# The last pair's attention and the last MLPs on TensorE: an order written out for the end of the kernel

## The chip, the cores and the metric

One core of one Trainium2 chip. The metric is the device time of one execution in microseconds (us), as the median of three executions. Times inside the trace count from the first instruction of the profiled execution. PE is TensorE (PEld its weight loads), ACT is ScalarE, DVE is VectorE, POOL is GpSimd, SP is SyncE.

## What is computed

Four transformer layers on x (8 sequences of 128 tokens, width 128), all in fp32. Each layer is self attention, cross attention on a small context, and an MLP, each with its own norm ahead and a residual after it. The end of the last layer, cut to what matters here:

```python
q = _heads(h2 @ W_q); k = _heads(ctx @ W_k); v = _heads(ctx @ W_v)   # 16 heads of 8 columns
out = _attend(q, k, v)                                               # softmax(q k^T / sqrt(8)) v
x = x + (out @ W_out + b_out)
h3 = _modulate(_ln(x), sh_mlp, sc_mlp)
hidden = jax.nn.gelu(h3 @ W_fc1 + b_fc1, approximate=True)           # 128 -> 512
x = x + (hidden @ W_fc2 + b_fc2)                                     # 512 -> 128
```

## The kernel before, in words

The 8 sequences go as 4 pairs of two. A pair in one of the 12 sublayers (4 layers, each self attention, cross attention, MLP) is an item, numbered `sublayer * 4 + pair`, so the last cross attention is items 40 to 43 and the last MLP items 44 to 47. Item 43 (`LAST_ITEM`) is the last attention item, and the MLP of its pair, item 47, can only follow it.

An attention item is cut into four quads of 4 heads, and each quad has a slot n, 0 to 127 (`LAST` is 127). All engines walk the same loop over slots, `for n in range(START, END)` with END = SLOTS + 8 = 136, and in every slot do what the functions `..._at(n)` name. For the narrow heads of the last layer a quad's work is spread like this: slot n: `scores` (L1244) on PE, then the row maximum (`take_top`, L1076) and the subtraction (`shift`, L1083) on DVE, of which ACT takes the last quarter (`shift_last`, L840). Slot n + 1: `turn` (L1314), 16 transposes of the shifted scores, then `exponents` (L851) on ACT, two halves. Slot n + 2, for the odd quads only: `apply_probs8` (L1299) multiplies the probabilities of two quads with the values. It has for each sequence and each of the two quads (its loop v) 4 matmuls of 32 output rows, and the second quad is added onto the first in PSUM. Each fp32 matmul stands in the trace as two weight loads and two matmuls, so the 16 matmuls are 32 rows; a transpose is one. The result, one tile of 128x256, goes to SBUF as `heads8`: ACT copies it (`copy_heads8`, L833), for the last pair of quads DVE (`copy_last_heads8`, L1110). Slot n + 3: `turn_heads8` (L1440) transposes it, and `divide8` (L1122) on DVE divides by the sums. After the item's last quad, `turn_back8` (L1328), a copy to `oT` (`take_back8` on ACT, `take_last_back8`, L1116, on DVE for item 43) and `project_out` (L1466). `add_residual` (L1168), the statistics (`take_stats`, L1011) and `normalize` on POOL (L686; for item 47 `finish_normalize`, L1025, on DVE) give `normed`, which `turn_norm` (L1383) transposes and `modulate` (L920) on ACT scales into hT.

An MLP item is `mlp_up` (L1336), four matmuls f = 0 to 3 of 256 columns (8 rows in the trace), two of them to a PSUM bank; `gelu` (L887) on ACT, four of 128x256, each pair of which waits for both matmuls of its bank; and `mlp_down` (L1351), 8 matmuls (16 rows). Exp and Gelu are in different tables of ACT, and a table load stands ahead of the first activation that needs another table.

PSUM has eight banks. Banks 0 to 3 hold the scores; banks 4 to 7 are a ring. What goes where is laid down by `ring_places` (L261), a planner that walks the same order as PE with rough costs for each step and gives every result the bank that comes free first (`place`, L269). On PE, `await_place` (L1228) waits until whatever was in the bank before has been taken out. So the planner's order must be that of PE, and its choice sets some of PE's waits.

For the last three items, 45 to 47, the slots of norm, up, gelu and down are given by hand (L104 to L107). `SPLIT` is item 45: its up is done in two halves, two slots apart. In slots 127 to 134 this gives PE the order: turn(127); turn_heads8(125); up of 45, f = 0 and 1; products of quads 126 and 127; turn_heads8(127); turn_norm(46); up of 45, f = 2 and 3; turn_back8(43); project_out(43); up of 46; down of 45; turn_norm(47); up of 47; down of 46; down of 47. ACT has: exponents(127); modulate(46); gelus of 45; gelus of 46; modulate(47); gelus of 47. The planner's places for this stretch put up of 45 (f = 0 and 1) in bank 6 and turn_back8(43) in bank 6 after it. SP stores each pair when its last residual is done (L664 to L668).

```python
            def await_place(key):
                for before in dict.fromkeys(PLACE[key][1]):
                    if before is not None:
                        pe.wait_ge(*taken(before))
                return ring(key)
...
            if kind == "up":
                return hidden_ready, F * PLAIN_MLP[i] + F // 2 * (key[2] + 1)
```

Of the kernel before, what the change touches and what calls it, by code (L numbers as in the profile page):

```python
# [10 lines left out]
P = 128  # L11
B = 8
NB = 2
PAIRS = B // NB
W = NB * P
# [7 lines left out]
F = 4  # L23
# [77 lines left out]

TAIL_NORM = {ITEMS - 3: SLOTS - 2, ITEMS - 2: SLOTS + 2, ITEMS - 1: SLOTS + 5}  # L104
TAIL_UP = {ITEMS - 3: SLOTS, ITEMS - 2: SLOTS + 3, ITEMS - 1: SLOTS + 5}
TAIL_GELU = {ITEMS - 3: SLOTS + 2, ITEMS - 2: SLOTS + 4, ITEMS - 1: SLOTS + 5}
TAIL_DOWN = {ITEMS - 3: SLOTS + 4, ITEMS - 2: SLOTS + 6, ITEMS - 1: SLOTS + 6}  # L107

SPLIT = ITEMS - 3


def mlp_slot(i):
# [9 lines left out]
def up_slot(i):  # L122
    return TAIL_UP.get(i, mlp_slot(i) + among_narrow(i))
# [72 lines left out]


def gelus_at(n):
    return [i for i in MLP_ITEMS if TAIL_GELU.get(i, up_slot(i)) == n]


def downs_at(n):
# [58 lines left out]
def ring_places():  # L261
# [20 lines left out]
    def place_up(n, i):  # L282
        nonlocal act
        if n in QUAD:
            act += TABLES
        if n in WIDE_NO and i not in GLU_MLP:

            at = min((range(r, r + 2) for r in range(RING_AT, BANKS, 2)), key=lambda some: max(free[r] for r in some))
            for u in range(2):
                place(("up", i, u), among=(at[u],))  # L290
        else:
            for u in range(F if i in GLU_MLP else 1 if i == SPLIT else 2):
                place(("up", i, u))
        if n in QUAD:
            act += TABLES

    place(("mod", 0))
    for n in range(START, END):
        if n - 2 in WIDE_NO:
            pe = max(pe, probs[n - 2])  # L300
            place(("heads", n - 2), 2)
        if n == BACK_AT + 1:
            places["scores", n] = (LENT, [there[r] for r in LENT])
        shifted = dve
# [24 lines left out]
        for i in early_norms_at(n):  # L329
            place(("norm", i))  # L330
        if pair_end(n - 2):
            pe = max(pe, probs[n - 2])
            place(("heads8", n - 2))
        if n in MOD_AT:
            place(("mod", MOD_AT[n]))
        if n in CTX_TURN_AT:
            place(("ctx", CTX_TURN_AT[n]))
        if n in CTX_NORM_AT:
            place(("ctx_norm", CTX_NORM_AT[n]))
        if n in CTX_PROJ_AT:  # L340
            place(("ctx_proj", CTX_PROJ_AT[n]))
        if n >= SLOTS and pair_end(n - 3):
            place(("o8", n - 3))
        for i in norms_at(n):
            place(("norm", i))
        for m in wide_qk_at(n):
            place(("qk", m, 0))
            place(("qk", m, 1))
            if m in ROPE_NO:
                dve += 1.4  # L350
        for i in results_at(n):
            if among_narrow(i):
                place(("out", i))
        for i in ups_at(n):
            if among_narrow(i):
                place_up(n, i)
        for i in narrow_qk_at(n):
            place(("qk8", i))
        if n < SLOTS and pair_end(n - 3):
            place(("o8", n - 3))  # L360
        for i, part in wide_v_at(n):
            place(("v", i, part))
        for i in narrow_v_at(n):
            place(("v8", i))
        for i in results_at(n):
            if not among_narrow(i):
                place(("out", i))
        if up_slot(SPLIT) + 2 == n:
            place(("up", SPLIT, 1), among=[r for r in range(BANKS) if r != places["up", SPLIT, 0][0][0]])
        for i in ups_at(n):  # L370
            if not among_narrow(i):
                place_up(n, i)
    return places


# [31 lines left out]
def build(nc, x, ctx, small, mod_weights, weights, out):  # L407
# [3 lines left out]
    with ExitStack() as stack:  # L411
# [417 lines left out]
        def _(act):  # L829
# [135 lines left out]
                nc.scalar.copy(v64[e % 2][:, b, 8 * half:8 * half + 8, 0:HALF],  # L965
                               ring(("v", i, part)).rearrange("p (h d) -> p h d", d=HALF)).then_inc(v64_ready, 1)

            for n in range(START, END):
                if n - 3 in ROPE_NO:
                    take_back(n - 3)  # L970
                if n - 1 in QUAD:
                    exponents(n - 1, 0)
                for i in back8_at(n):
                    if i != LAST_ITEM:
                        take_back8(i)
                if n in SHARED_NO:
                    shift_last(n)
                if n - 1 in QUAD:
# [2 lines left out]
                    take_back(n - 2)  # L981
                for i in early_norms_at(n):
                    modulate(i)
                if pair_end(n - 2) and n - 2 != LAST:
                    copy_heads8(n - 2)
                if n == min(CTX_NORM_AT):
                    act.wait_ge(rest_loaded, 16)
# [17 lines left out]
                for i in gelus_at(n):  # L1005
                    if not among_narrow(i):
                        gelu(i)

        @block.vector
        def _(dve):  # L1010
# [99 lines left out]
            def copy_last_heads8():  # L1110

                dve.wait_ge(heads_ready, QUAD_NO[LAST] + 1)
                dve.wait_ge(o8_turned, PAIR_NO[LAST] - 1)
                nc.vector.tensor_copy(heads8[PAIR_NO[LAST] % 2][:], ring(("heads8", LAST))[:, 0:W]).then_inc(last_heads8_copied, 1)

            def take_last_back8():  # L1116
                e = ATT_ITEM[LAST_ITEM]
# [107 lines left out]
        def _(pe):  # L1225
# [58 lines left out]
            def apply_probs(n):  # L1284
# [6 lines left out]
                for b in range(NB):  # L1291
                    for h in range(4):
                        for half in range(2):
                            rows = slice(HALF * half, HALF * half + HALF)
                            last = mm(ps[rows, at[b], h * (HALF + 1):(h + 1) * (HALF + 1)], probsT[PROBS_AT[n]][:, block_no(n, h, b), rows],  # L1295
                                      v64[e % 2][:, b, 4 * q + h, :], start=True, stop=True)
                last.then_inc(heads_ready, 1)

            def apply_probs8(n):  # L1299
# [193 lines left out]
            project_mods(0)  # L1493
            run_idle(1)
            pe.wait_ge(consts_ready, 14)
            for n in range(START, END):
                if n - 2 in WIDE_NO:
                    apply_probs(n - 2)
                if n in QUAD:
# [20 lines left out]
                    turn_ctx_norm(CTX_NORM_AT[n])  # L1520
                if n in CTX_PROJ_AT:
                    project_ctx(CTX_PROJ_AT[n])
                if n >= SLOTS and pair_end(n - 3):
                    turn_heads8(n - 3)
                for i in norms_at(n):
                    turn_norm(i)
                    if i == 0:
# [9 lines left out]
                for i in narrow_qk_at(n):  # L1537
                    project_qk8(i)
                    if i == 0:
                        run_idle(6)  # L1540
                if n < SLOTS and pair_end(n - 3):
                    turn_heads8(n - 3)
                for i, part in wide_v_at(n):
                    project_v(i, part)
# [5 lines left out]
                for i in results_at(n):  # L1550
                    if not is_mlp(i):
                        project_out(i)
                    elif not among_narrow(i):
                        mlp_down(i)
                if up_slot(SPLIT) + 2 == n:
                    mlp_up(SPLIT, range(F // 2, F))
                for i in ups_at(n):
                    if not among_narrow(i):
                        mlp_up(i, range(F // 2 if i == SPLIT else F))


def pack_weights(inputs):
# [133 lines left out]
```

## Time and profile before

| what | value |
|---|---|
| executions of before | 743.51, 744.01, 745.97 us |
| median | 744.01 us |
| the profiled execution, its own time | 743.58 us |
| its span, first to last instruction | 741.8 us |
| mean granted clock of TensorE | 0.995 |
| PE busy over the span | 701.7 us (95%) |
| DVE, ACT, POOL busy | 507.4, 438.5, 372.8 us |
| chain that ended last, by engine | PE 73%, DVE 12%, ACT 5%, POOL 4%, issue 4% |

The profile's span is 1.8 us shorter than that execution's time, and that execution lies 0.43 us below the median. A busy share of PE counts matmuls in a pipeline, so 95% is not 95% of its peak. The change touches only the last 22 us or so, so the timeline of that stretch says more than any sum over the span.

### The profile page before, as it was taken

Reading aid. Unit: us, or ns where it says so; the run is one execution under the profiler, and the core shown is the slowest. Engines: PE = TensorE matmul, PEld = TensorE weight load, DVE = VectorE, ACT = ScalarE, POOL = GpSimd, SP = SyncE. Lnnn points to the kernel's source line nnn. Section 1 sums busy time; section 2 is a strip of 40 time slices with the busy share of each in tenths; the row PEclk is TensorE's granted clock in tenths of the full one; section 3 lists DMA queues with packets and bytes.
Section 4 is the critical chain, followed back from the end, with each engine's and each line's share of the span. In section 5 each row is a group of like instructions: output and inputs, shape, how many; then the busy total and the mean of one; then the engine's idle time right before and its main releaser. Section 6 shows DMA issues by size and latency. Waiting matters only on the chain.

```text
span 741.8 us, 24635 instructions
## 1 busy us (share of the span) xinstructions
PE 701.7 (95%) x10258; PEld 579.0 (78%) x10258; DVE 507.4 (68%) x820; ACT 438.5 (59%) x972; POOL 372.8 (50%) x586
## 2 busy tenths in 40 slices
PE   8999989998999999999999999999999988999876
PEld 7777767777887887887888888888888877777665
DVE  4798867795788789767554546555545576888772
ACT  3667777746445445547485455546466556677854
POOL 5467647999999999888311301110102314434321
PEclk9999999999999999999999999999999999999999
DMA  8400300000000020000003000000000000000000
GB/s 319 189 3 2 116 3 2 2 2 2 2 2 2 3 111 6 3 2 3 2 2 115 2 1 3 3 2 2 2 2 1 2 2 2 3 2 4 2 10 22
DMA packets 5677, 17.75 MB, mean 24 GB/s; under 512 B 1472, under 2 KB 3776, under 8 KB 4800
## 3 DMA queue, kind: packets, MB, share of 16 engines
q1 hardware_dynamic: 5568, 16.18, 5.9%
q8 instruction: 83, 1.36, 0.8%
q14 instruction: 26, 0.21, 0.1%
HBM read 15.65 MB, written 0.52 MB: 22 GB/s over the span
## 4 chain that ended last, share of the span: by engine, by line
PE 73%; DVE 12%; ACT 5%; POOL 4%; issue 4%; DMA 1%; SPq 0%; POOLq 0%; ACTq 0%; DVEq 0%
PE ps L1479 9%; PE ps L1295 9%; PE ps L1413 8%; PE ps L1455 7%; PE ps L1414 6%; PE ps L1324 6%; DVE top L1080 6%; PE ps L1280 5%; PE ps L1261 5%; DVE shifted L1093 4%; PE ps L1347 4%; PE ps L1270 4%; PE ps L1360 4%; PE ps L1310 3%; PE ps L1436 2%
## 5 line engine op out<-in xcount | busy, mean ns | idle before, releaser
L861 ACT ACTIVATE probsT<-ps 128x512 f32<-128x512 f32 x216 | 122.4, 601 | 139.6 <-PE ps L1324 136.6
L1080 DVE TENSOR_REDUCE top<-ps 128x8 f32<-128x1024 f32 x128 | 156.3, 1221 | 30.5 <-PE ps L1261 19.3
L1093 DVE TENSOR_TENSOR shifted<-ps,top 128x1024 f32<-128x1024 f32 (+1 forms) x128 | 141.2, 1103 | 4.4
L690 POOL TENSOR_TENSOR var_eps<-mean_var,epsilon 128x2 f32<-128x2 f32 x47 | 9.7, 206 | 263.0 <-DVE mean_var L1022 263.0
L768 POOL TENSOR_TENSOR qk<-unrotated,small_sb 128x512 f32<-128x512 f32 x64 | 99.4, 1573 | 11.5 <-ACT unrotated L938 11.5
L884 ACT COPY oT<-ps 128x256 f32<-128x256 f32 x128 | 41.7, 383 | 91.5 <-PE ps L1436 91.5
L1324 PE MATMUL ps<-small_sb,shifted 64*128 64x64 f32 x2048 | 89.0, 226 | 3.2 <-DVE mod_sum L1052 1.1
L1295 PEld LDWEIGHTS ps<-v,probsT 128*64 128x64 f32 x2048 | 65.0, 137 | 32.8 <-issue 23.9
L1144 DVE TENSOR_TENSOR by_cos<-unrotated,small_sb 128x512 f32<-128x512 f32 x64 | 70.3, 1117 | 23.9 <-ACT unrotated L938 22.1
L1324 PEld LDWEIGHTS ps<-small_sb,shifted 64*128 64x128 f32 x2048 | 76.6, 139 | 12.5 <-issue 5.8
L774 POOL TENSOR_TENSOR qk<-by_cos,qk 128x512 f32<-128x512 f32 x64 | 84.6, 1341 | 0.0
L1413 PE MATMUL ps<-hT,wide_w 128*128 128x256 f32 x256 | 82.3, 403 | 1.2 <-ACT probsT L861 1.0
L1172 DVE TENSOR_TENSOR xs<-ps,xs 128x256 f32<-128x256 f32 x48 | 20.2, 420 | 83.2 <-PE ps L1479 62.7
L1295 PE MATMUL ps<-v,probsT 128*64 128x65 f32 x2048 | 73.8, 224 | 1.5 <-ACT oT L884 1.2
L1479 PEld LDWEIGHTS ps<-wide_w,oT 128*128 128x128 f32 x512 | 59.6, 192 | 7.2 <-issue 7.0
L1479 PE MATMUL ps<-wide_w,oT 128*128 128x128 f32 x512 | 59.8, 275 | 0.0
L1413 PEld LDWEIGHTS ps<-hT,wide_w 128*128 128x128 f32 x256 | 43.9, 191 | 9.5 <-issue 1.4
L1102 DVE RECIPROCAL inv<-ps 128x8 f32<-128x8 f32 x64 | 12.4, 194 | 54.1 <-PE ps L1295 53.8
L1106 DVE TENSOR_TENSOR o<-ps,inv 128x512 f32<-128x512 f32 x64 | 44.2, 691 | 2.2
L965 ACT COPY v<-ps 128x512 f32<-128x512 f32 x64 | 37.8, 591 | 13.2 <-PE ps L1455 13.1
L708 POOL TENSOR_SCALAR normed<-xs,rstd,offset 128x128 f32<-128x128 f32 x92 | 42.7, 474 | 4.8
L926 ACT ACTIVATE hT<-ps,mods 128x128 f32<-128x128 f32 x96 | 39.8, 483 | 8.5 <-PE ps L1388 8.5
(131 smaller groups left out, 1309.7 us busy)
## 6 DMA issues: line engine op xcount, KB each, us to landing
wide_w<-weights_dram SPq DMA_DIRECT2D x4, 2048.0 KB, 8.6
w_sb<-weights_dram SPq DMA_DIRECT2D x3, 512.0 KB, 12.0
wide_w<-mod_w_dram SPq DMA_DIRECT2D x1, 1408.0 KB, 11.2
small_sb<-small_dram SPq DMA_DIRECT2D x1, 1233.5 KB, 8.2
w_sb<-weights_dram SPq DMA_DIRECT2D x4, 256.0 KB, 11.6
w_sb<-weights_dram SPq DMA_DIRECT2D x1, 768.0 KB, 13.3
xs<-x_dram SPq DMA_DIRECT2D x4, 128.0 KB, 3.4
out_dram<-xs SPq DMA_DIRECT2D x4, 128.0 KB, 1.8
```

The source lines that it names most:

```text
L768: nc.gpsimd.tensor_tensor(qk[c][:, 1 - j, :].rearrange("p (j n) -> p j n", n=P), unrotated[u][:, j, :].rearrange("p (j n) -> p j n", n=P), ...
L774: nc.gpsimd.tensor_tensor(qk[c][:, j, :], by_cos[u][:, j, :], qk[c][:, j, :], op).then_inc(rotated_ready, 1)
L861: nc.scalar.activation(probsT[PROBS_AT[n]][:, :, HALF * half:HALF * half + HALF], ring(("turned", n, half)).rearrange("p (j n) -> p j n", ...
L1080: nc.vector.tensor_reduce(top[k % 2][:].rearrange("p (h b) -> p h b", h=banks), score_blocks(n), AX.X, ALU.max, negate=True).then_inc(top_ ...
L1093: nc.vector.tensor_tensor(shifted[k % 2][:, 0:some * each, :].rearrange("p (h b) m -> p h b m", b=each), score_blocks(n)[:, 0:some], top[k ...
L1144: nc.vector.tensor_tensor(by_cos[k % 2][:, j, :].rearrange("p (j n) -> p j n", n=P), unrotated[k % 2][:, j, :].rearrange("p (j n) -> p j n ...
L1295: last = mm(ps[rows, at[b], h * (HALF + 1):(h + 1) * (HALF + 1)], probsT[PROBS_AT[n]][:, block_no(n, h, b), rows], v64[e % 2][:, b, 4 * q ...
L1324: last = nc.tensor.transpose(dst[half][:, j * HALF:(j + 1) * HALF], shifted[k % 2][rows, j, :], ident[rows, rows])
L1413: mm(dst[:, 0:W], weight(s, "q")[:, cols], hT[p][:], start=True, stop=True)
L1414: mm(dst[:, W:2 * W], weight(s, "k")[0:depth, cols], kv[0:depth, :], start=True, stop=True).then_inc(qk_projected, 1)
L1455: mm(dst, kv[0:depth, b * P:(b + 1) * P], weight(s, "v")[0:depth, half * 512:(half + 1) * 512], start=True, stop=True).then_inc(v_projecte ...
L1479: last = mm(dst[:, b * P:(b + 1) * P], oT[e % 2][:, g, b * P:(b + 1) * P], weight(sub(i), "o")[:, g * P:(g + 1) * P], start=(g == 0), stop ...
```

## The change

The slot loops of PE, of ACT and of the planner now end at SLOTS (slot 127 is the last), and what follows is written out. DVE, POOL and SP keep their loops over all slots. Once the last scores have been read (PE waits for them ahead of turn(127) anyway), the planner frees banks 0 to 3 with nothing to wait for. The last products are made in two steps, quad 126 (`apply_last_probs8(0)`) and quad 127 (`apply_last_probs8(1)`), each with its own semaphore step. Since both sequences' accumulations are then open at once, each sequence has a bank of its own, and DVE's copy reads from two banks. The up of item 45 is made in pieces f = 0, f = 1, f = 2 and 3 between the attention's steps. turn_norm(46) goes behind turn_back8(43), and on ACT the gelus of item 45 go ahead of modulate(46). The down of 47 has its own slot on DVE.

By the planner's rule the new order gives these banks: heads of the last pair 6 and 7 (taken before by the output of item 42 and the heads of quad 125), heads8 turned for 125: 0, up of 45: 1 and 2, heads8 turned for 127: 3, turn_back8(43): 5 (before it turn(127), first half), turn_norm(46): 4, out of 43: 6, up of 46: 7 and 0, out of 45: 1, turn_norm(47): 3, up of 47: 2 and 5, out of 46: 4.

```diff
-TAIL_UP = {ITEMS - 3: SLOTS, ITEMS - 2: SLOTS + 3, ITEMS - 1: SLOTS + 5}
-TAIL_GELU = {ITEMS - 3: SLOTS + 2, ITEMS - 2: SLOTS + 4, ITEMS - 1: SLOTS + 5}
-TAIL_DOWN = {ITEMS - 3: SLOTS + 4, ITEMS - 2: SLOTS + 6, ITEMS - 1: SLOTS + 6}
-
-SPLIT = ITEMS - 3
+TAIL_UP = {ITEMS - 3: SLOTS + 1, ITEMS - 2: SLOTS + 4, ITEMS - 1: SLOTS + 5}
+TAIL_DOWN = {ITEMS - 3: SLOTS + 4, ITEMS - 2: SLOTS + 6, ITEMS - 1: SLOTS + 7}
...
@@ ring_places @@
-    for n in range(START, END):
+    for n in range(START, SLOTS):
...
+    pe = max(pe, dve)
+    place(("turned", LAST, 0))
+    place(("turned", LAST, 1))
+    probs[LAST] = act
+    for r in range(RING_AT):
+        there[r], free[r] = None, pe
+    place(("heads8", LAST), 2)
+    place(("o8", LAST - 2))
+    place(("up", TAIL[0], 0))
+    pe = max(pe, probs[LAST])
+    place(("up", TAIL[0], 1))
+    place(("o8", LAST))
+    place(("back8", LAST_ITEM))
+    place(("norm", TAIL[-2]))
+    place(("out", LAST_ITEM))
+    for u in range(2):
+        place(("up", TAIL[1], u))
+    place(("out", TAIL[0]))
...
@@ scalar @@
-            for n in range(START, END):
+            for n in range(START, SLOTS):
...
+            for half in range(2):
+                exponents(LAST, half)
+            gelu(TAIL[0])
+            modulate(TAIL[-2])
+            gelu(TAIL[-2])
+            modulate(TAIL[-1])
+            gelu(TAIL[-1])
@@ copy_last_heads8, vector @@
-                nc.vector.tensor_copy(heads8[PAIR_NO[LAST] % 2][:], ring(("heads8", LAST))[:, 0:W]).then_inc(last_heads8_copied, 1)
+                nc.vector.tensor_copy(heads8[PAIR_NO[LAST] % 2][:].rearrange("p (b n) -> p b n", b=NB),
+                                      ring_pair(("heads8", LAST))[:, :, 0:P]).then_inc(last_heads8_copied, 1)
@@ tensor @@
+            def apply_last_probs8(v):
+                k, (i, q) = QUAD_NO[LAST], QUAD[LAST]
+                e = NARROW_ITEM[i]
+                if v == 0:
+                    await_place(("heads8", LAST))
+                    pe.wait_ge(v8_ready, e + 1)
+                dst = ring_pair(("heads8", LAST))
+                pe.wait_ge(probs_ready, 2 * (k - 1 + v) + 2)
+                cols = slice(9 - 9 * v, 9 - 9 * v + GROUP)
+                for b in range(NB):
+                    for r in range(4):
+                        last = mm(dst[GROUP * r:GROUP * r + GROUP, b, 0:P], v8[e % 2][:, b, 4 * r + q - 1 + v, cols],
+                                  probsT[PROBS_AT[LAST - 1 + v]][:, NB * r + b, :], start=(v == 0), stop=(v == 1))
+                last.then_inc(heads_ready, 1)
...
-            for n in range(START, END):
+            for n in range(START, SLOTS):
...
+            turn(LAST)
+            apply_last_probs8(0)
+            turn_heads8(LAST - 2)
+            mlp_up(TAIL[0], range(0, 1))
+            apply_last_probs8(1)
+            mlp_up(TAIL[0], range(1, 2))
+            turn_heads8(LAST)
+            mlp_up(TAIL[0], range(2, F))
+            turn_back8(LAST_ITEM)
+            turn_norm(TAIL[1])
+            project_out(LAST_ITEM)
+            mlp_up(TAIL[1])
+            mlp_down(TAIL[0])
+            turn_norm(TAIL[2])
+            mlp_up(TAIL[2])
+            mlp_down(TAIL[1])
+            mlp_down(TAIL[2])
```

## Rows read from the trace of the kernel before

**Rows 1.** The page, its first line: the span.

```profile
span 741.8 us, 24635 instructions
```

**Rows 2.** Waits, all engines, 706 to 742: waiter, waited for, us, times, longest.

```profile
PE ps L1333 <- ACT hidden L902: 2.2, 1, 2.2
```

**Rows 3.** Windows: stretch, length, busy PE, PEld, DVE, ACT, POOL, granted clock, DMA.

```profile
724.00:728.00 4.00, 1.40 (x7) 0.71 (x6) 0.76 (x3) 3.66 (x7) 0.21 (x1) 1.00 0.02 4
```

**Rows 4.** Timeline of PE: start, us, line, tiles, count, idle before and releaser.

```profile
719.70 0.71 PE L1324 MATMUL ps<-small_sb,shifted 64*128 64x64 f32 x16 [0.15 <-issue]
720.34 0.44 PE L1448 MATMUL ps<-small_sb,heads 128*128 128x128 f32 x2
720.61 1.03 PE L1347 MATMUL ps<-hT,w_sb 128*128 128x256 f32 x4
721.68 1.08 PE L1310 MATMUL ps<-probsT,v 128*32 128x128 f32 x32
723.38 0.41 PE L1448 MATMUL ps<-small_sb,heads 128*128 128x128 f32 x2 [0.63 <-DVE heads L1114]
723.68 0.41 PE L1388 MATMUL ps<-small_sb,normed 128*128 128x128 f32 x2
723.93 1.03 PE L1347 MATMUL ps<-hT,w_sb 128*128 128x256 f32 x4
727.14 0.44 PE L1333 MATMUL ps<-small_sb,o 128*128 128x128 f32 x2 [2.18 <-ACT hidden L902]
728.19 0.68 PE L1479 MATMUL ps<-w_sb,oT 128*128 128x128 f32 x4 [0.61 <-DVE oT L1120]
728.71 1.89 PE L1347 MATMUL ps<-hT,w_sb 128*128 128x256 f32 x8
730.44 1.95 PE L1360 MATMUL ps<-w_sb,hidden 128*128 128x128 f32 x16
732.22 0.38 PE L1388 MATMUL ps<-small_sb,normed 128*128 128x128 f32 x2
733.55 1.97 PE L1347 MATMUL ps<-hT,w_sb 128*128 128x256 f32 x8 [0.94 <-issue]
735.35 3.73 PE L1360 MATMUL ps<-w_sb,hidden 128*128 128x128 f32 x32
```

**Rows 5.** Timeline of ACT, end of the kernel.

```profile
718.83 0.62 ACT L861 ACTIVATE probsT<-ps 128x512 f32<-128x512 f32 x1
...
720.45 1.09 ACT L861 ACTIVATE probsT<-ps 128x512 f32<-128x512 f32 x2 [0.74 <-PE ps L1324]
724.13 0.81 ACT L926 ACTIVATE hT<-ps,mods 128x128 f32<-128x128 f32 x2 [2.60 <-PE ps L1388]
724.96 1.28 ACT L902 ACT_TABLE_LOAD   x1
726.25 1.57 ACT L902 ACTIVATE hidden<-ps,small_sb 128x256 f32<-128x256 f32 x4
...
732.64 0.81 ACT L926 ACTIVATE hT<-ps,mods 128x128 f32<-128x128 f32 x2 [1.16 <-PE ps L1388]
```

**Rows 6.** Timeline of DVE, end of the kernel.

```profile
719.58 0.42 DVE L1172 TENSOR_TENSOR xs<-ps,xs 128x256 f32<-128x256 f32 x1 [0.42 <-PE ps L1479]
...
722.82 0.42 DVE L1114 COPY heads<-ps 128x256 f32<-128x256 f32 x1 [1.42 <-PE ps L1310]
...
724.13 0.29 DVE L1133 TENSOR_TENSOR o<-ps,inv 128x128 f32<-128x128 f32 x1
727.62 0.42 DVE L1120 COPY oT<-ps 128x256 f32<-128x256 f32 x1 [3.20 <-PE ps L1333]
...
731.42 0.60 DVE L1034 TENSOR_SCALAR normed<-xs,rstd,offset 128x128 f32<-128x128 f32 x2
```

**Rows 7.** Timeline of ACT, 13 to 17: the kernel's first Exp.

```profile
14.37 1.28 ACT L861 ACT_TABLE_LOAD   x1
16.15 0.60 ACT L861 ACTIVATE probsT<-ps 128x512 f32<-128x512 f32 x1 [0.50 <-PE ps L1324]
```

More of the change, by code:

```diff
@@ L99, in attention_out_slot @@
     return FIRST[i] + (QUADS + 3 if is_narrow(i) else QUADS + 2 if is_rope(i) else QUADS + 1)
+TAIL = range(ITEMS - 3, ITEMS)
 TAIL_NORM = {ITEMS - 3: SLOTS - 2, ITEMS - 2: SLOTS + 2, ITEMS - 1: SLOTS + 5}
-TAIL_UP = {ITEMS - 3: SLOTS, ITEMS - 2: SLOTS + 3, ITEMS - 1: SLOTS + 5}
-TAIL_GELU = {ITEMS - 3: SLOTS + 2, ITEMS - 2: SLOTS + 4, ITEMS - 1: SLOTS + 5}
-TAIL_DOWN = {ITEMS - 3: SLOTS + 4, ITEMS - 2: SLOTS + 6, ITEMS - 1: SLOTS + 6}
-SPLIT = ITEMS - 3
+TAIL_UP = {ITEMS - 3: SLOTS + 1, ITEMS - 2: SLOTS + 4, ITEMS - 1: SLOTS + 5}
+TAIL_DOWN = {ITEMS - 3: SLOTS + 4, ITEMS - 2: SLOTS + 6, ITEMS - 1: SLOTS + 7}
 def mlp_slot(i):
@@ L198, in gelus_at @@
 def gelus_at(n):
-    return [i for i in MLP_ITEMS if TAIL_GELU.get(i, up_slot(i)) == n]
+    return ups_at(n)
 def downs_at(n):
@@ L291, in place_up @@
         else:
-            for u in range(F if i in GLU_MLP else 1 if i == SPLIT else 2):
+            for u in range(F if i in GLU_MLP else 2):
                 place(("up", i, u))
@@ L341, in ring_places @@
             place(("ctx_proj", CTX_PROJ_AT[n]))
-        if n >= SLOTS and pair_end(n - 3):
-            place(("o8", n - 3))
         for i in norms_at(n):
@@ L358, in ring_places @@
             place(("qk8", i))
-        if n < SLOTS and pair_end(n - 3):
+        if pair_end(n - 3):
             place(("o8", n - 3))
@@ L367, in ring_places @@
                 place(("out", i))
-        if up_slot(SPLIT) + 2 == n:
-            place(("up", SPLIT, 1), among=[r for r in range(BANKS) if r != places["up", SPLIT, 0][0][0]])
         for i in ups_at(n):
@@ L372, in ring_places @@
                 place_up(n, i)
+    pe = max(pe, dve)
[16 more added lines that the diff above has]
+    place(("out", TAIL[0]))
+    place(("norm", TAIL[2]))
+    for u in range(2):
+        place(("up", TAIL[2], u))
+    place(("out", TAIL[1]))
+    place(("out", TAIL[2]))
     return places
@@ L973, in _ @@
                 for i in back8_at(n):
-                    if i != LAST_ITEM:
-                        take_back8(i)
+                    take_back8(i)
                 if n in SHARED_NO:
@@ L983, in _ @@
                     modulate(i)
-                if pair_end(n - 2) and n - 2 != LAST:
+                if pair_end(n - 2):
                     copy_heads8(n - 2)
@@ L1522, in _ @@
                     project_ctx(CTX_PROJ_AT[n])
-                if n >= SLOTS and pair_end(n - 3):
-                    turn_heads8(n - 3)
                 for i in norms_at(n):
@@ L1540, in _ @@
                         run_idle(6)
-                if n < SLOTS and pair_end(n - 3):
+                if pair_end(n - 3):
                     turn_heads8(n - 3)
@@ L1554, in _ @@
                         mlp_down(i)
-                if up_slot(SPLIT) + 2 == n:
-                    mlp_up(SPLIT, range(F // 2, F))
                 for i in ups_at(n):
                     if not among_narrow(i):
-                        mlp_up(i, range(F // 2 if i == SPLIT else F))
+                        mlp_up(i)
+            turn(LAST)
[15 more added lines that the diff above has]
+            mlp_down(TAIL[2])
 def pack_weights(inputs):
```

## The prediction

> **What bounds the kernel now.** The change leaves slots up to 127 as they are, so I read the end alone. The span is 741.8 us [rows 1]; the profiled execution took 743.58 us, so 1.8 us lie around the span and are kept. First view, the waits from 706 us on. The longest wait of PE that sits in the code touched is 2.2 us of turn_back8(43) (L1333) for ACT's gelus (L902) [rows 2]. No gelu feeds that transpose: it waits for bank 6, in which the first half of item 45's up lies until two gelus have read it. Second view, the window 724 to 728: PE is busy for 1.40 of 4.00 us and ACT for 3.66, at a granted clock of 1.00 [rows 3]. Third view, PE's timeline, to be read as a list of start times: the order of the slots, with holes of 2.18 us ahead of L1333, 0.63 ahead of turn_heads8(127) (L1448), 0.61 ahead of project_out(43) (L1479), 0.94 ahead of the last up (L1347) [rows 4]. From the up of 46 at 728.71 to the end it is one chain: up 46, down 45, turn_norm(47), hT(47) on ACT, up 47, two downs. So the question is when the up of 46 can start; what comes behind it is unchanged.
>
> **The change, step by step.** Turn(127) starts at 719.70 as before, and the next group can start at 720.34 [rows 4].
>
> 1. Products of quad 126. Their exponents end at 719.45 (718.83 + 0.62) [rows 5], the residual that frees bank 6 at 720.00 (719.58 + 0.42) [rows 6]: neither is waited for. The 32 rows of the old products take 1.08 us, of which the last one's own duration is about 0.22, so 16 rows hold PE for 0.43: 720.34 to 720.77. This is work moved out of the path into time in which ACT makes the exponents.
> 2. turn_heads8(125), 0.27 (720.34 to 720.61 before): to 721.04. Then the up's f = 0: 8 rows of an up hold PE for 1.73 (728.71 to 730.44), so 2 rows 0.43: to 721.47 [rows 4].
> 3. The exponents of 127 end at 721.54 (720.45 + 1.09) [rows 5], and PE took them up at 721.68. PE is there by 721.47, so the products of quad 127 start at 721.68 as before, but are half: results at 721.68 + 0.43 + 0.22 = 722.33 where it was 722.76. DVE's copy started at 722.82 [rows 6] and now starts at 722.39, to 722.81. It reads as many elements, in two banks. An extra cost of that is bounded by nothing and by its own 0.42 once more; I take nothing, as the count is the same.
> 4. f = 1 fills 722.11 to 722.54, with results by 722.77, inside the wait for that copy. turn_heads8(127) moves from 723.38 to 722.95. f = 2 and 3 follow 0.30 later, at 723.25, hold PE for 0.86, and give results at 724.28 (1.03 as in the row at 723.93) [rows 4].
> 5. divide8(127) ended at 724.42 (724.13 + 0.29) [rows 6], now 723.99. turn_back8(43) goes to bank 5, which only the exponents held: it starts when PE is free, at 724.11. The copy to oT follows 0.48 later (727.14 to 727.62 before), at 724.59, and project_out(43) 0.57 after that (727.62 to 728.19): 725.16. turn_norm(46) lies in that gap. The 2.18 us hole is gone, and project_out is 3.03 us earlier. It holds PE for 0.52 (728.19 to 728.71): to 725.68.
> 6. ACT is what is late next. Its queue after the exponents is table load, gelus of 45, modulate(46), where modulate(46) stood first. The load takes 1.28 [rows 5]. It can run ahead of the wait for the up: the load at 14.37 followed straight on the work before it, ended at 15.65, and the Exp then still waited 0.50 for PE until 16.15 [rows 7]. So it runs from 721.56 to 722.84, hidden by the products. The gelus f = 0 and 1 start then: two took 0.85 (726.25 to about 727.10, where the transpose was let go), to 723.70. The gelus f = 2 and 3 wait for 724.28 and take 0.85: 724.32 to 725.17. modulate(46) takes 0.81: to 726.00. The up of 46 starts 0.10 later, as the up of 47 at 733.55 after hT at 733.45 (732.64 + 0.81) [rows 4, 5]: 726.10. That is 0.42 behind project_out's end.
> 7. 728.71 to 726.10 is 2.61 less. An up that starts after a wait holds PE for 1.80 (733.55 to 735.35) where this one took 1.73, which gives back 0.07: **2.54 us**. Behind it down of 45 from 727.90 to 729.68. By then normed(47) must be there. It took 3.83 us from project_out(43) (728.19 to 731.42 + 0.60 = 732.02), hence 729.00, 0.7 us in time. So turn_norm(47), up 47 (now 731.01) and the downs (732.81) keep their distances, and the span ends at about 739.3 us.
>
> The extra semaphore steps (one product group more, two pieces of up more) I cost at nothing: they fall in PE's waits for exponents and copy, of 0.2 and 0.4 us. If that cover were gone, each is bounded by nothing and by the 0.15 us of issue ahead of turn(127) [rows 4]. The instructions moved carry no DMA; the stores wait for the residuals as before, and the new slot of down 47 on DVE only renames a place in a queue that is empty.
>
> Sum: 743.58 - 2.54 = 741.04 for the profiled execution, which lies 0.43 under the median; against the median of 744.01 it is **741.5 us**, 0.34% less. A measurement of this kernel can tell some 0.3% from no change, that is 741.8 us: the forecast lies barely beyond it.
>
> **The skill against the trace.** In the trace the Gelu after the load at 724.96 starts at 726.25, so a switch costs 1.29 us, and 0.02 lie between the activation before and the load [rows 5]. The Trainium skill (ScalarE: Activation LUTs, "What ACT_TABLE_LOAD costs") states 1283 ns for the load and a drain of some 1380 ns with it, 2.66 us for every switch. By that rule, as an estimate, the gelus start at 724.22, the up of 46 at 726.7 and the total is 742.0. The row shows no such drain; I go by the row.
>
> **Rivals.**
>
> - *The table load stays exposed.* If it runs only when the up's f = 1 is there, it takes 722.77 to 724.05, and the four gelus follow in one piece of 1.57 [rows 5], to 725.64; hT(46) at 726.5, the up of 46 at 726.6: 2.1 us less, 741.9. For it: the new kernel has the wait and the load at the same place. Against it: the load of rows 7. Chance 0.12.
> - *A bank is still held.* If turn_back8(43) waited for a bank with gelus in it, or the chain behind project_out(43) became the bound, part of the gain comes back. With the bank of f = 2 and 3, turn_back8 starts at 725.2, project_out at 726.25, the up of 46 at 726.8; normed(47) then comes at 726.25 + 3.83 = 730.1 and turn_norm(47) at 730.3, 1.9 us less: 742.1. With a bank whose release stands behind item 45's whole ScalarE queue it would be no gain, 744.0; the change would then not do what it says. The planner's places speak against both. Chances 0.08 and 0.03.
> - *ScalarE is faster than I count.* Then PE's own order binds, the up of 46 at 725.68, 3.0 us less: 741.0. Chance 0.05.
> - *Slower: TensorE's clock falls.* The place is PE after 724, where the new order again leaves holes. The level seen is the upper one, 2.4 GHz, also in the window with 1.40 us of matmul in 4.00 [rows 3]. If it fell to 1.2 GHz from the up of 46 on, the matmul time of that chain (1.80 + 1.78 + 1.80 + 3.73, about 9.1 us) would double, and the total be some 750.6; it decides from 2.5 us of matmul time at the lower level. Against it: the longest hole was 2.18 us without a fall, and the longest is now about 0.6. Chance 0.04.
>
> **How the numbers follow.** The forecast has 0.68 and 2.2 to 2.9 us of gain (the two bounds of issue and copy on one side, tighter matmuls on the other), 741.1 to 741.8 against the median. The medians of three executions scatter: the three shown span 2.5 us, two of them 0.5 us. So the range goes from 3.0 us of gain less 0.6 of scatter, 740.4, up through the exposed load and the held bank with 1.4 us of scatter, 743.5. Faster by over 0.3% needs 2.2 us: three quarters of the forecast (0.51), the faster ScalarE (0.05) and a third of the exposed load (0.04), 0.60. Slower by over 0.3% is the clock alone, 0.04. The rest, 0.36, is within 0.3%.
>
> **What would show it.** Right: no wait of L1333 for L902; a table load that begins by 721.6 and ends before the first gelu may start; a products group of 16 rows with the copy some 0.43 us earlier; project_out(43) at about 725.2; the up of 46 at 726.1 waiting for ACT's hT, not for PE; distances from there to the end as before, span 739.3. Wrong: a load that starts after 722.7, a gap between load and gelu with the up done, turn_norm(47) waiting for normed, any stretch with a clock under 1.00, or a changed time before 719.

## The result, and the profile after

The changed kernel took 739.31 us (median of 6 executions, 737.71 to 741.36) against 743.94 us for the kernel before on the same chip (6 executions). The ratio is 0.9944, with a 95% interval from 0.9926 to 0.9962. The two medians lie 4.6 us apart and the ratio puts the gain at 4.2 us, where 2.5 were forecast; the time is below the low end of the range, 740.4 us. The profiled execution took 739.35 us with a span of 737.6 us.

PE's timeline of the changed kernel from turn(127) on, the rows that answer to [rows 4] (start, us, line, tiles, count, idle before). L1338 are the products quad by quad, L1390 the up, L1403 the down, L1376 turn_back8, L1522 project_out, L1491 turn_heads8, L1431 turn_norm:

```profile
718.22 0.71 PE L1367 MATMUL ps<-small_sb,shifted 64*128 64x64 f32 x16 [0.15 <-issue]
718.86 0.65 PE L1338 MATMUL ps<-probsT,v 128*32 128x128 f32 x16
719.44 0.44 PE L1491 MATMUL ps<-small_sb,heads 128*128 128x128 f32 x2
719.71 0.60 PE L1390 MATMUL ps<-hT,w_sb 128*128 128x256 f32 x2
720.24 0.64 PE L1338 MATMUL ps<-probsT,v 128*32 128x128 f32 x16
720.82 0.70 PE L1390 MATMUL ps<-hT,w_sb 128*128 128x256 f32 x2
721.43 0.44 PE L1491 MATMUL ps<-small_sb,heads 128*128 128x128 f32 x2
721.71 1.03 PE L1390 MATMUL ps<-hT,w_sb 128*128 128x256 f32 x4
722.64 0.41 PE L1376 MATMUL ps<-small_sb,o 128*128 128x128 f32 x2
722.89 0.38 PE L1431 MATMUL ps<-small_sb,normed 128*128 128x128 f32 x2
723.66 0.68 PE L1522 MATMUL ps<-w_sb,oT 128*128 128x128 f32 x4 [0.39 <-DVE oT L1147]
724.41 1.97 PE L1390 MATMUL ps<-hT,w_sb 128*128 128x256 f32 x8
726.21 1.95 PE L1403 MATMUL ps<-w_sb,hidden 128*128 128x128 f32 x16
728.00 0.38 PE L1431 MATMUL ps<-small_sb,normed 128*128 128x128 f32 x2
729.32 1.97 PE L1390 MATMUL ps<-hT,w_sb 128*128 128x256 f32 x8 [0.94 <-issue]
```

Read it as distances from turn(127), which starts at 718.22. turn_back8(43) comes 4.42 us after it (7.44 before), project_out(43) 5.44 (8.49), the up of 46 6.19 (9.01), turn_norm(47) 9.78 (12.52), and the end of the span, 737.56, 19.34 (22.09). No row waits for a gelu any more; the longest holes left are 0.39 us for oT and 0.94 us ahead of the last up, which stood there before as well. The two groups of 16 products hold their place on either side of the up's f = 0.

ACT of the changed kernel, which answers to [rows 5]:

```profile
718.97 1.09 ACT L881 ACTIVATE probsT<-ps 128x512 f32<-128x512 f32 x2 [0.74 <-PE ps L1367]
720.07 1.28 ACT L922 ACT_TABLE_LOAD   x1
721.55 0.84 ACT L922 ACTIVATE hidden<-ps,small_sb 128x256 f32<-128x256 f32 x2 [0.20 <-PE ps L1390]
722.77 0.84 ACT L922 ACTIVATE hidden<-ps,small_sb 128x256 f32<-128x256 f32 x2 [0.38 <-PE ps L1390]
723.50 0.81 ACT L946 ACTIVATE hT<-ps,mods 128x128 f32<-128x128 f32 x2
```

The table load begins 0.01 us after the exponents and runs while PE makes the second products; the gelu at 721.55 then waits 0.20 us for PE, not for the load. The gelus f = 2 and 3 wait 0.38 us for theirs, and modulate(46) ends at 724.31, 0.10 ahead of the up of 46: that is the wait that sets the up, as forecast.

DVE of the changed kernel, [rows 6]:

```profile
720.95 0.42 DVE L1140 COPY heads<-ps 128x256 f32<-128x256 f32 x1 [0.46 <-PE ps L1338]
...
723.09 0.42 DVE L1147 COPY oT<-ps 128x256 f32<-128x256 f32 x1 [0.60 <-PE ps L1376]
...
726.89 0.60 DVE L1060 TENSOR_SCALAR normed<-xs,rstd,offset 128x128 f32<-128x128 f32 x2
```

The two-bank copy at 720.95 takes 0.42 us, as the one-bank copy did. normed(47) is ready at 727.49, 0.5 us ahead of its transposes.

So from turn(127) to the end the change gives 22.09 - 19.34 = 2.75 us. But the spans differ by 741.8 - 737.6 = 4.2 us, and 1.5 us of that lie ahead of turn(127) (719.70 against 718.22), where no instruction differs. Two things differ there. The windows of the kernel before (stretch, length, busy times of PE, PEld, DVE, ACT, POOL, granted clock, DMA) have a clock of 0.89 in 14 to 30 us and of 0.91 in 160 to 180 us:

```profile
14.00:30.00 16.00, 13.06 (x228) 10.77 (x232) 12.09 (x17) 10.47 (x25) 8.78 (x25) 0.89 0.86 338
...
160.00:180.00 20.00, 17.89 (x263) 14.30 (x256) 12.67 (x15) 12.02 (x26) 19.49 (x21) 0.91 0.01 2
```

The changed kernel has a clock of 1.00 in 14 to 30 us, and the same 0.91 in 160 to 180 us:

```profile
0.00:14.00 14.00, 10.04 (x72) 9.15 (x72) 6.46 (x28) 4.04 (x9) 7.62 (x29) 1.00 0.81 277
14.00:30.00 16.00, 13.41 (x264) 10.94 (x268) 12.19 (x17) 11.42 (x28) 8.26 (x23) 1.00 0.88 345
...
160.00:180.00 20.00, 17.86 (x216) 13.87 (x216) 12.08 (x14) 12.98 (x26) 19.45 (x19) 0.91 0.01 2
```

And one pair of projection matmuls at the very start, the same instruction in both, takes 1.00 us in the kernel before, though the granted clock of that window reads 1.00. That is about the rate of the 1.2 GHz level: in e2 below the same pair takes 1.06 us where the granted clock reads 0.50:

```profile
8.55 1.00 PE L1425 MATMUL ps<-hT,w_sb 128*128 128x256 f32 x2
```

In the changed kernel it takes 0.59 us, the rate of the 2.4 GHz level:

```profile
8.13 0.59 PE L1468 MATMUL ps<-hT,w_sb 128*128 128x256 f32 x2
```

The first row maximum on DVE comes 0.63 us earlier in the changed kernel, the seventh 1.66. These are the first ones, before and changed:

```profile
12.46 1.23 DVE L1080 TENSOR_REDUCE top<-ps 128x8 f32<-128x1024 f32 x1 [2.32 <-DMA small_sb<-small_dram]
```

```profile
11.83 1.23 DVE L1106 TENSOR_REDUCE top<-ps 128x8 f32<-128x1024 f32 x1 [2.50 <-DMA small_sb<-small_dram]
```

In both the wait ahead is put down to a load, so the 0.63 us need not be the slower matmuls; which of the two it is, no run shows.

### The profile page after: what moved, and what is told of

Read it like the earlier page. It is cut to its first block, busy times and chain, and to the rows that moved or that the text cites. A ratio compares the mean times of both kernels' runs of the same rounds, so it can differ in the third digit from the quotient of the medians.

```text
span 737.6 us, 24635 instructions
## 1 busy us (share of the span) xinstructions
PE 698.7 (95%) x10258; PEld 576.3 (78%) x10258; DVE 507.3 (69%) x820; ACT 438.5 (59%) x972; POOL 372.3 (50%) x586
## 4 chain that ended last, share of the span: by engine, by line
PE 73%; DVE 13%; ACT 4%; POOL 4%; issue 4%; DMA 1%; SPq 0%; POOLq 0%; ACTq 0%; DVEq 0%
PE ps L1522 9%; PE ps L1322 9%; PE ps L1456 8%; PE ps L1498 7%; PE ps L1457 6%; DVE top L1106 6%; PE ps L1367 6%; PE ps L1307 5%; PE ps L1288 5%; DVE shifted L1119 4%; PE ps L1390 4%; PE ps L1297 4%; PE ps L1403 4%; PE ps L1353 3%; PE ps L1479 2%
## 5 line engine op out<-in xcount | busy, mean ns | idle before, releaser
L1522 PEld LDWEIGHTS ps<-wide_w,oT 128*128 128x128 f32 x512 | 59.6, 192 | 7.2 <-issue 7.0
L1522 PE MATMUL ps<-wide_w,oT 128*128 128x128 f32 x512 | 59.8, 275 | 0.0
```

The source lines that it names most:

```text
L1522: last = mm(dst[:, b * P:(b + 1) * P], oT[e % 2][:, g, b * P:(b + 1) * P], weight(sub(i), "o")[:, g * P:(g + 1) * P], start=(g == 0), stop ...
```

## The experiments

Two questions: which part of the change gives the 2.75 us, and where the rest of the difference comes from. All kernels were compared with the kernel before on one chip per group. Distances below count from the start of turn(127) in each kernel's own profile, which takes what happens ahead of it out of the comparison.

**e1 and e2: the same two kernels again.** No edit.

> The changed kernel once more, unchanged, for the 1.5 us by which turn(127) began earlier (718.22 for 719.70 us) although nothing ahead of it was changed. In the trace before, TensorE's clock was at 1.2 GHz longer at the start and once more near 26 us. Theory A, chance: the times of the changed kernel spread with the mean granted clock (0.993 at 741 us, 0.998 at 739, 1.000 at 737.7) and will do so again here, 737.5 to 741.5 us, and in the profile the stretch from turn(127) to the end is 19.4 us whatever the start does. Theory B, the change itself makes the start faster: turn(127) begins at 718.2 to 718.3 us in this profile too, and at 719.7 in every profile of the old start.

> The kernel before, unchanged, run as an experiment, so that each of its runs comes with its granted clock. Theory A: the same spread as the changed kernel, 2.7 us higher: 740.3 us at clock 1.000, some 742 at 0.998, 744 at 0.993; turn(127) somewhere between 717 and 720 us in its profile, and 22.1 us from there to the end. Theory B: 743.5 to 744.2 us in nearly every run, turn(127) at 719.7, and at the same clock more than 2.7 us above the changed kernel.

e1: 739.58 us, ratio 0.9955 (0.9939 to 0.9971), turn(127) at 718.02 and 19.33 us from there. e2: 743.15 us, ratio 0.9999 (0.9984 to 1.0013), turn(127) at 720.79 and 22.01 us from there. The kernel before, run as an experiment, spread from 740.50 us at a mean granted clock of 1.000 to 745.50 at 0.993, and its turn(127) was 1.1 us later than in the first profile. So the time of the same kernel moves by more than the change gives, and B in its strong form (always 719.7) is gone. But the ratio of e1 still said 3.3 us, so a statistical form of B stayed open.

The windows of e2:

```profile
0.00:14.00 14.00, 11.19 (x72) 10.17 (x72) 5.53 (x27) 3.19 (x7) 6.95 (x27) 0.88 0.81 279
14.00:30.00 16.00, 13.73 (x204) 10.91 (x205) 11.18 (x16) 10.28 (x24) 8.37 (x22) 0.79 0.87 343
...
160.00:180.00 20.00, 17.86 (x268) 14.20 (x265) 12.35 (x19) 11.06 (x23) 19.23 (x24) 0.91 0.01 2
```

The clock is below full in all three stretches. No instruction of the change lies in any of them.

**e3: the banks alone.** The kernel before, one edit in the planner.

```diff
             place(("turned", n - 1, 1))
             probs[n - 1] = act
+            if n == SLOTS:
+                pe = max(pe, dve)
+                for r in range(RING_AT):
+                    there[r], free[r] = None, pe
```

> The kernel before with one part of the change alone: the planner frees banks 0 to 3 at slot 128, the order of all engines stays. Theory: the freed bank is nearly all of the gain. turn_back8(43) follows on the up at 5.1 us after turn(127) (7.44 before), the up of 46 starts when project_out(43) is through, 6.7 us after turn(127) (9.01 before), and from turn(127) to the end it is 19.8 us: 2.3 us less than before, 0.4 more than the changed kernel. Rival, the order carries the gain: without the products quad by quad and the gelus first, the bank alone gives under 1.5 us.

739.68 us, ratio 0.9959 (0.9946 to 0.9973). PE of e3 (L1328 is turn, L1337 turn_back8, L1483 project_out, L1351 the up):

```profile
720.35 0.71 PE L1328 MATMUL ps<-small_sb,shifted 64*128 64x64 f32 x16 [0.15 <-issue]
...
725.31 0.38 PE L1337 MATMUL ps<-small_sb,o 128*128 128x128 f32 x2
726.30 0.68 PE L1483 MATMUL ps<-w_sb,oT 128*128 128x128 f32 x4 [0.61 <-DVE oT L1124]
726.82 1.97 PE L1351 MATMUL ps<-hT,w_sb 128*128 128x256 f32 x8
```

turn_back8(43) (L1337 here) follows on the up without a wait, 4.96 us after turn(127), and the up of 46 comes at 6.47 and the end at 19.61. The theory stands: one planner decision gives 22.05 - 19.61 = 2.4 us of the 2.7.

**e4: the products in one piece.** The changed kernel, with the whole products behind the up's f = 0 and 1 (and their places in that order).

```diff
             turn(LAST)
-            apply_last_probs8(0)
             turn_heads8(LAST - 2)
-            mlp_up(TAIL[0], range(0, 1))
-            apply_last_probs8(1)
-            mlp_up(TAIL[0], range(1, 2))
+            mlp_up(TAIL[0], range(0, 2))
+            apply_last_probs8(0)
+            apply_last_probs8(1)
             turn_heads8(LAST)
```

> The changed kernel with the products of quads 126 and 127 in one piece again, behind the up's f = 0 and 1; banks and the rest of the order as changed. Theory: DVE's copy, turn_heads8(127) and all behind it come 0.43 us later, as 16 more rows stand between the exponents and the copy: from turn(127) to the end 19.8 us (19.38 changed). Rival: ScalarE's table load and gelus cover it and it costs under 0.15 us.

741.29 us, ratio 0.9966 (0.9951 to 0.9980). PE of e4:

```profile
716.66 0.71 PE L1367 MATMUL ps<-small_sb,shifted 64*128 64x64 f32 x16 [0.15 <-issue]
...
718.54 1.08 PE L1338 MATMUL ps<-probsT,v 128*32 128x128 f32 x32
720.17 0.44 PE L1491 MATMUL ps<-small_sb,heads 128*128 128x128 f32 x2 [0.55 <-DVE heads L1140]
...
723.14 1.97 PE L1390 MATMUL ps<-hT,w_sb 128*128 128x256 f32 x8
```

turn_heads8(127) comes 3.51 us after turn(127) (3.21 changed), and the end at 19.64, 0.31 later. Nearer the theory's 0.43 than the rival's 0.15: the split saves 16 rows of matmul between exponents and copy, 0.43 us, and gives 0.14 back, since its second group started 2.02 us after turn(127) and not 1.88 as here.

**e5: modulate(46) first on ACT.**

```diff
-            gelu(TAIL[0])
             modulate(TAIL[-2])
+            gelu(TAIL[0])
             gelu(TAIL[-2])
```

> The changed kernel with modulate(46) ahead of the gelus of item 45 on ACT, as before the change. Theory, from the changed kernel's trace: modulate(46) waits for turn_norm(46), so the table load is pushed behind it and no longer hidden; the gelus end 8.8 us after turn(127) instead of 5.4, the up of 46 starts at 6.1 (6.19 changed), the down of 45 waits for the gelus and starts at 8.8 (7.99 changed), and from turn(127) to the end it is 20.2 us (19.34). Rival: PE's order hides it as well, 19.3 to 19.5 us.

741.12 us, ratio 0.9969 (0.9957 to 0.9982). PE of e5:

```profile
719.41 0.71 PE L1367 MATMUL ps<-small_sb,shifted 64*128 64x64 f32 x16
...
725.40 1.97 PE L1390 MATMUL ps<-hT,w_sb 128*128 128x256 f32 x8
728.32 2.02 PE L1403 MATMUL ps<-w_sb,hidden 128*128 128x128 f32 x16 [0.96 <-ACT hidden L922]
```

The up of 46 starts at 5.99, a little earlier, but the down of 45 waits 0.96 us for the gelus and starts at 8.91; the end is at 20.33, 1.0 us later than changed. The wait of 0.96 us is shorter than the table load of 1.28 us, so the load alone, no longer hidden, is enough to make it; that nothing else in the order on ACT pays is not shown. In e3 modulate(46) also goes first, but turn_norm(46) stands ahead of the up's second half there, and the down of 45 does not wait: which suggests that modulate first costs this much only together with turn_norm(46) behind turn_back8(43).

**e6: half of a down in the last hole.** The changed kernel, with the hole of 0.94 us ahead of the last up filled (the planner's places in that order, and the semaphore step of the down only with its second half).

```diff
             turn_norm(TAIL[2])
+            mlp_down(TAIL[1], range(0, 1))
             mlp_up(TAIL[2])
-            mlp_down(TAIL[1])
+            mlp_down(TAIL[1], range(1, NB))
             mlp_down(TAIL[2])
```

> The changed kernel with the first sequence's half of item 46's down (8 rows) moved between turn_norm(47) and the up of 47, into the 0.94 us in which PE waits for hT(47). Theory: from turn(127) to the end 18.7 us (19.34 changed), as the last down then waits about 0.2 us for the gelus of 47: a gain of 0.64 us. Rival: the last gelus bound the end already and it gives under 0.2 us.

740.59 us, ratio 0.9962 (0.9949 to 0.9976). PE of e6:

```profile
720.52 0.71 PE L1367 MATMUL ps<-small_sb,shifted 64*128 64x64 f32 x16
...
730.30 0.38 PE L1432 MATMUL ps<-small_sb,normed 128*128 128x128 f32 x2
730.51 1.06 PE L1403 MATMUL ps<-w_sb,hidden 128*128 128x128 f32 x8
731.62 1.97 PE L1390 MATMUL ps<-hT,w_sb 128*128 128x256 f32 x8
733.42 3.21 PE L1403 MATMUL ps<-w_sb,hidden 128*128 128x128 f32 x24
```

8 rows of the down lie between turn_norm(47) and the up, which starts 11.10 us after turn(127) as in the changed kernel. The end is at 18.80, 0.53 us less, nearer the 0.64 of the theory than the rival's 0.2. The timed executions can't tell it: their mean clock was 0.9947, that of the changed kernel 0.9957, and such a difference is worth as much.

**e7: the hole filled with idle matmuls.** The kernel before. Was the clock falling in the hole?

```diff
                 if up_slot(SPLIT) + 2 == n:
                     mlp_up(SPLIT, range(F // 2, F))
+                    run_idle(8)
```

> The kernel before with 8 idle matmuls (16 rows, 1.8 us, into a bank whose scores are read) in PE's 2.18 us hole ahead of turn_back8(43); nothing waits for them. Theory C, that the hole also lets TensorE's clock fall in some executions and that the change wins by keeping it up: median 742.4 us or less, mean granted clock about 0.996. Theory A, that the clock's falls lie at the start and by chance: 743.2 us and a mean clock of 0.994 to 0.995, as the kernel before; 22.1 us from turn(127) to the end in both.

742.75 us, ratio 0.9997 (0.9984 to 1.0010), mean clock 0.9950. PE of e7:

```profile
718.10 0.71 PE L1324 MATMUL ps<-small_sb,shifted 64*128 64x64 f32 x16 [0.15 <-issue]
...
723.12 1.95 PE L1486 MATMUL ps<-still 128*128 128x128 f32 x16
725.47 0.44 PE L1333 MATMUL ps<-small_sb,o 128*128 128x128 f32 x2 [0.40 <-ACT hidden L902]
```

The wait for the gelus shrinks from 2.18 to 0.40 us and nothing else moves: 22.01 us to the end. The median alone lay between the theories, the ratio says no change. The granted clock of the tail was 1.00 with and without the idle matmuls.

**e8: the changed kernel a third time.**

> The changed kernel a third time, on the chip of the other three. At clock 1.000 it should be 2.75 us under the kernel before (737.7 against 740.5 us). Theory A: with more executions its mean clock comes to 0.9945 like the others', its median to 740.3 us, and the ratio towards 0.9963. Theory B, that the change also makes the start faster: median 739.3 to 739.6 us and mean clock 0.996 once more.

739.96 us, ratio 0.9956 (0.9939 to 0.9972), mean clock 0.9952, turn(127) at 720.11 and 19.33 us from there. The clock came down and the ratio did not: undecided. Its one execution at clock 1.000 took 739.43 us and not 737.7, so the mean clock alone does not fix the time.

**e9a to e9d: four more profiles of the kernel before.**

> The kernel before, one profile, to see where TensorE's clock falls from one execution to the next. Theory C: in four profiles one or two show 1.2 GHz behind turn_back8(43), and there more than 22.1 us from turn(127) to the end. Theory A: falls at the start and near 170 us only, and 22.1 us to the end in all four; turn(127) anywhere from 716.7 to 721 us.

> As the first look: theory C wants a fall of the clock behind turn_back8(43) in one or two of the four, theory A in none.

> As the first look: theory C wants a fall of the clock behind turn_back8(43) in one or two of the four, theory A in none.

> As the first look: theory C wants a fall of the clock behind turn_back8(43) in one or two of the four, theory A in none.

744.23, 743.84, 744.02 and 741.96 us. 22.01, 22.09, 22.00 and 22.08 us from turn(127) to the end, and no fall of the clock in that stretch in any of them. Theory C is out, with all seven profiles of the kernel before at 22.0 to 22.1.

**e10a to e10d: more executions.** Three times the changed kernel, once the kernel before.

> The changed kernel again, for the mean over more executions. Theory A, chance: the mean granted clock of these three together is 0.994 to 0.995, that of e10d's and the comparison's executions the same within 0.0005, and the mean difference falls to 2.6 to 3.1 us. Theory B, the change shifts the start: the clock stays 0.0012 or more above, the difference 3.3 us or more.

> As e10a: theory A a mean clock of 0.994 to 0.995 and a difference of 2.6 to 3.1 us, theory B 0.996 and 3.3 us or more.

> As e10a: theory A a mean clock of 0.994 to 0.995 and a difference of 2.6 to 3.1 us, theory B 0.996 and 3.3 us or more.

> The kernel before as an experiment beside e10a to e10c. Theory A: its mean clock is that of the three within 0.0005. Theory B: 0.0012 or more below them. In both 22.0 to 22.1 us from turn(127) to the end.

e10a: 739.22 us, ratio 0.9933 (0.9920 to 0.9947), mean clock 0.9965. e10b: 739.90, 0.9941 (0.9925 to 0.9958), 0.9953. e10c: 740.82, 0.9949 (0.9933 to 0.9965), 0.9950. e10d: 744.15, 0.9994 (0.9981 to 1.0007), 0.9937. The profile of e10d caught an execution in which the granted clock is 1.00 from start to end:

```profile
0.00:14.00 14.00, 12.24 (x72) 10.84 (x72) 6.27 (x27) 3.96 (x9) 7.13 (x27) 1.00 0.82 286
14.00:30.00 16.00, 13.33 (x261) 10.86 (x264) 12.26 (x17) 11.43 (x28) 8.81 (x25) 1.00 0.86 337
...
160.00:180.00 20.00, 17.68 (x224) 13.68 (x223) 14.35 (x15) 14.60 (x30) 19.58 (x21) 1.00 0.01 2
```

It took 740.60 us, with turn(127) at 716.79 and 22.01 us from there. Its row maxima run ahead of those of the first profile of before by 0.6 us at the first, 1.6 by 32 us and 3.0 by 179 us, that is, at the two places where that one's clock is under 1.00 and at the start. All profiles of the two kernels, where "start" is turn(127):

| kernel | start, us | start to end, us | mean clock |
|---|---|---|---|
| before, e2, e9a, e9b, e9c, e9d, e10d | 719.70, 720.79, 720.43, 719.96, 720.23, 718.09, 716.79 | 22.09, 22.01, 22.01, 22.09, 22.00, 22.08, 22.01 | 0.995, 0.991, 0.993, 0.993, 0.993, 0.995, 1.000 |
| changed, e1, e8, e10a, e10b, e10c | 718.22, 718.02, 720.11, 717.38, 718.75, 718.34 | 19.34, 19.33, 19.33, 19.33, 19.33, 19.33 | 0.998, 0.995, 0.993, 0.998, 0.995, 0.995 |

The windows also say whether the change itself moves the start. Where profiles read the same granted clock in the three stretches, turn(127) begins within 0.7 us, whichever kernel it is:

| clock in 0 to 14, 14 to 30, 160 to 180 us | start of turn(127), kernel before | start of turn(127), a kernel with a changed tail |
|---|---|---|
| 1.00, 1.00, 1.00 | 716.79 (e10d) | 716.66 (e4) |
| 1.00, 1.00, 0.91 | none | 718.22 (changed), 718.10 (e7) |
| 1.00, 0.79, 1.00 | 718.09 (e9d) | 718.75 (e10b), 718.34 (e10c) |
| 1.00, 0.89, 0.91 | 719.70 (first profile) | 719.41 (e5) |
| 1.00, 0.79, 0.91 | 720.43, 719.96, 720.23 (e9a, e9b, e9c) | 720.11 (e8), 720.35 (e3), 720.52 (e6) |

(e1, e2 and e10a each have a set of readings of their own.) At the same falls now the one kernel is ahead and now the other, so in these profiles the start goes with the falls and not with the kernel. Of the 1.5 us between the first two profiles 1.0 came up between the first row maximum and the seventh (1.66 - 0.63), the stretch in which the kernel before reads 0.89. What the table can't say is why one kernel's executions meet fewer falls.

Over all executions that came with a granted clock: 102 of the kernel before have a mean of 743.57 us at 0.9941, 38 of the changed kernel 739.90 us at 0.9957. A straight line through both groups, with one slope for the clock and one step for the kernel, gives 0.45 us for each 0.001 of mean clock and a step of -2.93 us (standard error 0.15); with a constant of its own for each chip the step is -2.97 (0.17). So of the mean difference of 3.67 us, 2.9 are the kernel at an equal clock, which the profiles put at 2.7, and 0.0017 times 450, some 0.7 us, is the higher clock. That clock difference is four standard errors (0.0004) if the executions are independent of each other, which no run shows, so chance alone is a poor account of it: theory A's numbers for e10a to e10d (means alike within 0.0005, a difference of 2.6 to 3.1 us) did not come. Theory B's did, in the mean (0.9956 for the 18 changed executions, 0.9936 for the 29 of before beside them, 4.1 us apart), though not its mechanism: the start of the changed kernel is not always early, it was early more often.

## Why the prediction was wrong, point by point

- **The bound** was read rightly: the wait of turn_back8(43) for a bank under gelus. e3 frees the bank alone and gets 2.4 of 2.7 us.
- **Steps 1 to 4** (exponents, products by quads, copy, up in pieces) came as worked out: the copy 2.73 us after turn(127) where 2.69 were forecast, turn_heads8(127) 3.21 for 3.25. Two issue gaps of 0.20 us that I had costed at nothing stand ahead of turn_heads8(125) and of f = 1 on PE's weight loads, where there was room for them. The price of the products in one piece, 0.31 us by e4, is that of step 3 less 0.1.
- **Step 5**, project_out(43): 5.44 for 5.46. **Step 6**, ACT behind: the table load hidden (1.85 to 3.13 us after turn(127), forecast 1.86 to 3.14), the up of 46 at 6.19 for 6.40. Of the 0.2 us some 0.1 is an overlap: an activation starts about 0.1 us before the one ahead has ended (722.77 + 0.84 = 723.61 against 723.50), and I had laid them end to end. Another 0.07 is that the second pair of gelus started 4.55 us after turn(127) and not 4.62.
- **Step 7**, the rest unchanged: turn_norm(47) not waiting for normed, the end at 19.34 for 19.56. The term of the sum was 2.54 us and measured 2.75.
- **The rivals** on the table load, a held bank and a fall of the clock in the tail did not come. ScalarE was faster than counted, but by 0.2 us, and PE's own order did not come to bind. In the rival on the clock I had put the longest hole left at about 0.6 us; it is the 0.94 us ahead of the last up, which [rows 4] show.
- **The step that failed** is the scatter in "How the numbers follow", and with it the start "as before" in step by step. I took 0.6 us below the mechanism for scatter, from three executions of which two lay 0.5 us apart, and put the difference ahead of turn(127) at nothing, since no instruction differs. That start is not a constant: one and the same kernel has its turn(127) between 716.8 and 720.8 us and takes 740.5 to 746.0 us. The medians of the changed kernel alone, over its six groups, run from 739.22 to 740.82 us. Forecast and measured differ by 741.5 - 739.3 = 2.2 us: 0.2 is the tail (2.75 for 2.54), 0.4 that the 744.01 taken as base lies above the mean of the kernel before, 0.6 that this median lies below the mean of the changed kernel, and the last 0.9 are the higher mean clock (0.7) and what the fit leaves over it. Even the mean of 38 executions, 739.90 us, is below the range, so it is not only the luck of one group. I had named a changed time before 719 and a stretch with a clock under 1.00 as signs of being wrong. The first came, 1.5 us of it; the second stands in the changed kernel's profile near 170 us, and in that of before as well. What I had not seen is that the profile of before held the information: its mean clock of 0.995 says that some stretch was slower, and my range asked of the clock only whether it would fall at the end.

The Trainium skill (ScalarE: Activation LUTs, "What ACT_TABLE_LOAD costs") gives each switch a drain of some 1.38 us. In the changed kernel the load ends at 721.35 and the gelu waits until 721.55 for PE; by that rule it could not have started before 722.7. The measurement decides, and the forecast of 742.0 by the rule missed further.

**What stays open.** Why the executions of the changed kernel had a higher mean clock, though every instruction up to turn(127) is the same and no fall lies in the changed stretch of any profile of either kernel. The profiles show falls at different places of the first 30 us, and near 170 us in five of seven profiles of before and two of six of the changed kernel; that is too few to say which of them became rarer. How long the first matmuls stay at the lower level differs too, and the mean granted clock leaves that stretch out: the two idle matmuls near 5 us take 0.77 or 0.78 us in five of seven profiles of before and in one of six of the changed kernel, and 0.47 to 0.52 us in the others. The other kernels with the tail altered (e3 to e7, 56 executions) have 0.9951, between the two. No experiment moved the falls on its own, so neither a cause nor plain chance is shown for 0.7 us of the 3.7.

## What to carry to other kernels

A planner that keeps banks reserved after the phase that needed them can cost more than the order it plans, here 2.4 of 2.7 us: look for a wait on an engine whose result the waiting instruction does not read, and free the bank before reordering anything. Measure an edit of a late stretch from a point just ahead of it in each profile; here that distance repeated within 0.1 us while whole executions of one kernel spread over 5 us. And ask what a mean granted clock below 1 costs (here 0.45 us for each 0.001), and where it fell, before setting a range narrower than that.

## What the runs showed of the hardware

TensorE's clock fell to 1.2 GHz in some executions and not in others, at different points of an identical start: in all three stretches of e2, in none of e10d, and their turn(127) lie 4.0 us apart. The first matmuls ran at the lower level for a while as well, in the first profile of before past 9 us (the pair of 1.00 us at 8.55) and in e2 only to about 4 (two idle matmuls at 4.52 take 0.47 us, where before has 0.78 at 5.29); the granted clock reads 1.00 there, so it must be read from the durations. The Trainium skill (TensorE: Matmul & The Clock Gate, "What's actually happening") has the monitor behind the clock run free of the kernel's start; the differing places of the falls agree with that, and it would make the start's time a draw in each execution, though by that rule alone both kernels should have drawn alike. PE's idle stretch of 2.18 us in the tail brought no fall in seven profiles, and filling it (e7) left the distance to the end at 22.01 us. A DVE copy of 256 columns from two banks took the same 0.42 us as from one. A table load ran ahead of the wait of the Gelu behind it (720.07 to 721.35 us, the Gelu at 721.55), and in e4, where nothing was left to wait for, the Gelu started 0.02 us after the load.
